# One weight chunk per attention tile, four feed-forward tiles prepared early, VectorE steps interleaved

### What is the reference?

```python
x = x + attention(layernorm(x), ctx, ctx, bias)      # 16 heads, 77 keys, softmax, output projection
h = block_quant(layernorm(x)) @ block_quant(w_fc).T + b_fc
h = gelu(h)                                          # 512 -> 2048
x = x + block_quant(h) @ block_quant(w_proj).T + b_proj   # 2048 -> 512

def block_quant(v):          # blocks of 32 along the contracted dimension
    e = floor(log2(max(abs(block))))
    return round(v / 2**(e - 3)) * 2**(e - 3)
```

### Which lines change?

The weight chunks are spread: chunk 1 is scanned by VectorE ahead of tile 0, and chunks 2 to 7 one in each of tiles 0 to 5. Feed-forward tiles 0 to 3 are prepared in attention tiles 4 to 7, and the transposed tiles 0 and 1 are made in tiles 5 and 6. The load of the bias of tile 2 goes behind the first chunk's transposes. In the feed-forward loop the VectorE steps of the input and of the hidden tile, and of the two halves, alternate, and for tiles 1 and 2 the bias matmuls that open the hidden banks are issued by halves, the second behind the first half's products.

```diff
-        WQ_AT = {1: (2,), 2: (3, 4), 3: (5,), 4: (6,), 5: (7,)}
-        NORM_AT = {4: (0,), 5: (1,)}
-        PREP_AT = {6: (0, 1), 7: (2,)}
+        WQ_AT = {0: 2, 1: 3, 2: 4, 3: 5, 4: 6, 5: 7}
+        NORM_AT = {3: 0, 4: 1, 5: 2, 6: 3}
+        PREP_AT = {4: 0, 5: 1, 6: 2, 7: 3}
+        T3_AT = {5: 0, 6: 1}
...
-            load_bias(2)
...
-                if c + 3 < TILES:
-                    load_bias(c + 3)
+                if c + 2 < TILES:
+                    load_bias(c + 2)
...
+            weight_maxima(1, 0)
+            weight_maxima(1, 1)
+            scale_weights(1)
             for t in range(TILES):
...
-                    if t == 0:
-                        weight_maxima(1, 0)
-                        normalize_o(t)
-                        weight_maxima(1, 1)
-                        scale_weights(1)
...
+                if t in PREP_AT:
+                    s = PREP_AT[t]
+                    maxima_x(s)
+                    exponents_x(s)
+                    constants_x(s)
+                    if s < DVE_X:
+                        sums_x(s)
...
+                if t in WQ_AT:
+                    weight_maxima(WQ_AT[t], 0)
+                normalize_o(t)
+                if t in WQ_AT:
+                    weight_maxima(WQ_AT[t], 1)
+                    scale_weights(WQ_AT[t])
...
             for t in range(1, TILES):
+                prep = 2 <= t < TILES - 2
                 if t >= 3:
                     result(t - 3)
-                if t + 2 < TILES:
+                if prep:
                     maxima_x(t + 2)
                     exponents_x(t + 2)
+                maxima_h(t, 0)
+                if prep:
                     constants_x(t + 2)
-                maxima_h(t, 0)
-                sums_half(t, 0)
+                exponents_h(t, 0)
+                constants_h(t, 0)
+                sums_h(t, 0)
                 if t == 1:
+                    sums_h(t, 1)
                     residual(TILES - 1)
                     stats2(TILES - 1)
                     moments2(TILES - 1)
                 maxima_h(t, 1)
-                sums_half(t, 1)
+                if t > 1:
+                    sums_h(t, 1)
+                exponents_h(t, 1)
+                constants_h(t, 1)
+                sums_h(t, 2)
+                sums_h(t, 3)
...
-            def start_hidden(t):
+            def start_hidden(t, halves):
 
-                at_least(pe, h_sum, 4 * (t - 1) + 2)
-                for k in range(4):
+                at_least(pe, h_sum, 4 * (t - 1) + 2 * max(halves))
+                for k in range(2 * min(halves), 2 * max(halves) + 2):
...
+                if t in T3_AT:
+                    transpose_xq(T3_AT[t])
...
-                if t == TILES - 2:
-                    transpose_xq(0)
...
             for t in range(1, TILES):
-                start_hidden(t)
+                start_hidden(t, (0,) if t <= 2 else (0, 1))
                 pe.wait_ge(xq_t_ready, t + 1)
                 hidden(t, 0)
                 hidden(t, 1)
...
                 if t + 1 < TILES:
                     transpose_xq(t + 1)
+                if t <= 2:
+                    start_hidden(t, (1,))
                 hidden(t, 2)
                 hidden(t, 3)
```

More of the change, by code:

```diff
@@ L171, in xattn_ffn @@
         U_PAIRS, AM_BANK = ((0, 1), (2, 3), (6, 7)), 5
-        T3_BANKS, D_BANKS, T4_BANKS = (0,) + (4,) * (TILES - 1), (4,) * (TILES - 2) + (2, 4), (3, 0)
+        D_BANKS, T4_BANKS = (4,) * (TILES - 2) + (2, 4), (3, 0)
+        T3_BANKS = (0, 0) + (4,) * (TILES - 2)
         ham_late = bank[AM_BANK][:, 0:NB]
@@ L450, in _ @@
             for t in range(TILES):
[L451 to L454, removed]
                 if t >= 2:
                     rstd2(t - 2)
+                if t in PREP_AT:
+                    quantize_x(PREP_AT[t])
+                if t in WQ_AT:
+                    quantize_weights(WQ_AT[t])
             def quantize_hidden(t, hf):
@@ L475, in _ @@
                     rstd2(TILES - 3 + t)
-                if t + 2 < TILES:
+                if 2 <= t < TILES - 2:
                     quantize_x(t + 2)
@@ L588, in _ @@
                     evacuate_q(1, g, g % 2)
-                if last:
-                    evacuate_xq(1)
                 if t == 0:
@@ L594, in _ @@
                     exponentials(t + 1, 2, 1)
-                for s in NORM_AT.get(t, ()):
-                    normalize2(s)
-                if t == TILES - 2:
-                    evacuate_xq(0)
+                if t in T3_AT:
+                    evacuate_xq(T3_AT[t])
+                if t in NORM_AT and t < TILES - 3:
+                    normalize2(NORM_AT[t])
                 if t >= 1:
@@ L602, in _ @@
                     exponentials(t + 1, 3, 1)
-                if t == TILES - 2:
-                    normalize2(2)
+                if t in NORM_AT and t >= TILES - 3:
+                    normalize2(NORM_AT[t])
             for t in range(1, TILES):
-                if t + 2 < TILES:
+                if 2 <= t < TILES - 2:
                     normalize2(t + 2)
@@ L753, in maxima_h, with exponents_h @@
                                         apply_absolute_value=True).then_inc(h_amax, 1)
-            def constants_h(t, hf):
+            def exponents_h(t, hf):
                 dve.wait_ge(h_amax, 2 * t + hf + 1)
@@ L758, in constants_h @@
                 nc.vector.tensor_scalar(bits, bits, EXPONENT, None, ALU.bitwise_and).then_inc(h_exp, 1)
+            def constants_h(t, hf):
                 dve.wait_ge(h_exp, 2 * t + hf + 1)
@@ L770, in sums_h @@
                                         spread(hmag[:, t % 2, k * XB:(k + 1) * XB], XB, BLOCK), ALU.add).then_inc(h_sum, 1)
[L772 to L775, removed]
             def result(t):
@@ L816, in _ @@
             lower_xn(QT + 3)
+            weight_maxima(1, 0)
+            weight_maxima(1, 1)
+            scale_weights(1)
             for t in range(TILES):
-                if t + 1 < TILES:
+                last = t == TILES - 1
+                if not last:
                     bias_added(t + 1, 0)
@@ L826, in _ @@
                     maxima(t + 1, 1)
-                    if t == 0:
-                        weight_maxima(1, 0)
-                        normalize_o(t)
-                        weight_maxima(1, 1)
-                        scale_weights(1)
-                else:
+                elif last:
                     stats2(t - 2)
                     moments2(t - 2)
[L835 to L839, removed]
-                    maxima_h(0, 0)
[L841 to L855, removed]
+                if t in PREP_AT:
+                    s = PREP_AT[t]
[4 more added lines that the diff above has]
+                        sums_x(s)
+                if last:
+                    maxima_h(0, 0)
+                    exponents_h(0, 0)
+                    constants_h(0, 0)
+                    sums_h(0, 0)
+                    sums_h(0, 1)
+                if t in WQ_AT:
+                    weight_maxima(WQ_AT[t], 0)
+                normalize_o(t)
+                if t in WQ_AT:
+                    weight_maxima(WQ_AT[t], 1)
+                    scale_weights(WQ_AT[t])
                 for g in Q_AT.get(t, ()):
                     lower_q(1, g, g % 2)
-                if t == TILES - 1:
-                    sums_half(0, 0)
+                if last:
+                    maxima_h(0, 1)
+                    exponents_h(0, 1)
+                    constants_h(0, 1)
+                    sums_h(0, 2)
+                    sums_h(0, 3)
                 if t >= 1:
@@ L862, in _ @@
                 lower_o(t)
[L863 to L868, removed]
             stats2(TILES - 2)
@@ L976, in transpose_xq @@
                 at_least(pe, y_ready, t - 3)
+                dst = bank[T3_BANKS[t]].bitcast(BF16)[:, 0:D]
                 for c in range(DC):
-                    last = nc.tensor.transpose(bank[T3_BANKS[t]].bitcast(BF16)[:, c * P:(c + 1) * P],
-                                               xq[:, t % 2, c * P:(c + 1) * P], ident_bf[:])
+                    last = nc.tensor.transpose(dst[:, c * P:(c + 1) * P], xq[:, t % 2, c * P:(c + 1) * P], ident_bf[:])
                 last.then_inc(t3_done, 1)
-            def start_hidden(t):
-                at_least(pe, h_sum, 4 * (t - 1) + 2)
-                for k in range(4):
+            def start_hidden(t, halves):
+                at_least(pe, h_sum, 4 * (t - 1) + 2 * max(halves))
+                for k in range(2 * min(halves), 2 * max(halves) + 2):
                     rows = slice(k * HD, (k + 1) * HD)
@@ L1062, in _ @@
                 if t >= 1:
+                    if t == TILES - 2:
+                        pe.wait_ge(xq_t_ready, 1)
                     if t + 1 < TILES:
@@ L1078, in _ @@
                             pe.wait_ge(wchunk_out[i][hf], 16 * (WCHUNKS // 4))
-                    pe.wait_ge(xq_t_ready, 1)
-                    start_hidden(0)
+                    pe.wait_ge(xq_t_ready, 2)
```

(11 more changed lines are left out.)

### What does the profiler show before the change?

The page is one execution under the profiler, slowest core; times in us unless marked ns, Lnnn a source line. Parts: engine busy times, 40 slices in busy tenths (PEclk is TensorE's granted clock), DMA queues, the critical chain, the costliest instruction groups (busy, mean ns, idle before and its releaser), DMA issues.

```text
span 209.7 us, 3939 instructions; the slowest of 8 cores (206.9 to 209.7 us)
## 1 busy us (share of the span) xinstructions
PE 184.8 (88%) x1032; PEld 129.8 (62%) x1032; DVE 160.8 (77%) x273; ACT 97.6 (47%) x244; POOL 137.2 (65%) x148
## 2 busy tenths in 40 slices
PE   5379999986799997999999679992999999999993
PEld 5369857876787976988888446760343343444451
DVE  2598377798952999989999948698888888887841
ACT  0062523796643816668677458243235254152130
POOL 2397104699969249999999917437498687656330
PEclk9855599997999999999999969998599999999999
DMA  6899998149599975998983210022223242372721
GB/s 131 250 323 330 317 278 256 31 137 264 153 178 281 213 170 110 201 230 266 216 176 52 68 36 2 0 52 50 55 50 77 60 113 53 100 139 63 153 83 67
DMA packets 42375, 30.30 MB, mean 145 GB/s; under 512 B 33535, under 2 KB 34675, under 8 KB 42355
## 3 DMA queue, kind: packets, MB, share of 16 engines
q1 hardware_dynamic: 42163, 29.98, 58.9%
q0 software_dynamic: 192, 0.08, 0.2%
HBM read 19.91 MB, written 2.12 MB: 105 GB/s over the span
## 4 chain that ended last, share of the span: by engine, by line
PE 37%; DVE 22%; POOL 18%; issue 15%; DMA 3%; ACT 2%; DVEq 1%; SPq 1%; POOLq 0%; ACTq 0%
POOL hid L389 9%; PE psum L1017 7%; PE psum L992 5%; POOL hq L392 4%; PE psum L1033 3%; PE psum L904 3%; PE psum L907 3%; DVE psum L752 3%; PE psum L911 3%; DMA x_all<-x 3%; DVE hid L769 2%; POOL hq L467 2%; DVE ham L752 2%; PE psum L894 2%; PE psum L1041 2%
## 5 line engine op out<-in xcount | busy, mean ns | idle before, releaser
L467 POOL TENSOR_TENSOR hq<-hid,hmag 128x512 bf16<-128x512 f32 x24 | 24.6, 1047 | 20.7 <-DVE hid L769 20.7
L389 POOL TENSOR_TENSOR hid<-hid,hmag 128x1024 f32<-128x1024 f32 x16 | 30.6, 1915 | 10.2 <-DVE hmag L710 10.2
L500 ACT ACTIVATE prob<-prob,nmx 128x77 f32<-128x77 f32 x128 | 34.2, 350 | 2.1 <-DVE nmx L670 2.1
L530 ACT ACTIVATE psum<-psum 128x512 f32<-128x512 f32 x32 | 18.6, 584 | 32.0 <-PE psum L992 32.0
L992 PE MATMUL psum<-wfc_t,xn 128*128 128x512 bf16 x128 | 33.1, 405 | 0.0
L392 POOL TENSOR_TENSOR hq<-hid,hmag 128x1024 bf16<-128x1024 f32 x16 | 30.7, 1918 | 2.3
L1017 PE MATMUL psum<-wpj_t,prob 128*128 128x512 bf16 x128 | 29.1, 379 | 0.0
L947 PE MATMUL psum<-pairs 124*128 124x66 f32 (+1 forms) x160 | 20.7, 271 | 1.1 <-DVE xn_lo L638 0.8
L992 PEld LDWEIGHTS psum<-wfc_t,xn 128*128 128x128 bf16 x128 | 12.3, 103 | 15.2 <-issue 5.0
L1017 PEld LDWEIGHTS psum<-wpj_t,prob 128*128 128x128 bf16 x128 | 12.5, 98 | 14.8
L947 PEld LDWEIGHTS psum<-pairs 124*128 124x128 f32 x160 | 19.4, 191 | 2.2 <-issue 2.0
(11 more groups left out here) (113 smaller groups left out, 367.1 us busy)
## 6 DMA issues: line engine op xcount, KB each, us to landing
bias_in<-bias SPq DMA_DIRECT2D x8, 616.0 KB, 6.2
hid<-w_fc SPq DMA_DIRECT2D x8, 512.0 KB, 9.6
hid<-w_proj SPq DMA_DIRECT2D x8, 512.0 KB, 5.5
x_all<-x SPq DMA_DIRECT2D x8, 256.0 KB, 7.9
out<-x_all SPq DMA_DIRECT2D x8, 256.0 KB, 2.3
wfc_t<-wk SPq DMA_DIRECT2D x1, 1024.0 KB, 8.9
wpj_t<-wq SPq DMA_DIRECT2D x2, 512.0 KB, 10.6
wfc_t<-wv SPq DMA_DIRECT2D x1, 1024.0 KB, 12.0
```

Source lines behind the costliest of these rows:

```text
L389: nc.gpsimd.tensor_tensor(w, w, magic, ALU.add).then_inc(wchunk_sum, 1)
L467: nc.gpsimd.tensor_tensor(by_block(hq[:, t % 2, part], XB), by_block(hid_slot[t % 3][:, part], XB), spread(hmag[:, t % 2, k * XB:(k + 1) * ...
L500: last = nc.scalar.activation(part, part, ACT.Exp, bias=nmx[:, t % 2, h:h + 1])
L530: nc.scalar.activation(u_bank(t, k), u_bank(t, k), ACT.Gelu).then_inc(gelu_ready, 1)
```

### How long did it take before?

| | before |
|---|---|
| median of 3 runs | 212.35 us |
| the profiled execution | 211.22 us |
| its span, slowest core | 209.7 us |
| busy: TensorE / VectorE / ScalarE / GpSimd | 184.8 / 160.8 / 97.6 / 137.2 us |
| the chain that ended last: TensorE / VectorE / GpSimd / issue | 37 / 22 / 18 / 15% |

### Did it help?

Slower: a run takes 3.1% more time than it did.

The kernel after takes 218.79 us (median of 4 runs, 217.66 to 220.05) beside 212.52 us for the kernel before in the same session: ratio 1.0313, 95% interval 1.0271 to 1.0356. It is slower by 3.1%, and lies above the predicted range. The profiled execution took 218.55 us; its slowest core, core 3, has a span of 216.9 us, against 209.7 before.

A forecast was written before the change was run, and what follows sets the result against it. Three engines were taken as full in the middle attention tiles, so gains must come from TensorE's two long waits and the feed-forward loop. Sum: 1 + 5 - 4 - 4 - 1.5 = -3.5, forecast 209.0 us, range 205.0 to 214.0.

The forecast's parts named there:

- the price of the early scan: Attention tile 0: two scans of 1.21 us and a constant ahead of the bias additions, some 3 us later, net plus 1.
- The constant: Attention tile 0: the step after chunk 1's two scans, counted with them in the some 3 us by which the tile ends later.
- The 2 us that were to come back in tile 2: Attention tile 2: about 2 of tile 0's 3 us return, as it loses one of two weight chunks.
- VectorE bounds tiles 4 and 5: Attention tiles 4 and 5: each holds a weight chunk and a preparation, 2 to 3 us a tile, plus 5 together.
- the gain in tile 6: TensorE's 3.04 us wait for GpSimd's rounding of tile 0 goes, with about 1 us of slow clock: minus 4.
- the feed-forward part: Feed-forward: minus 4 for the 4.19 us wait for hidden sums and its clock, minus 1.5 from VectorE's gaps in four tiles.
- two reasons given for the wait: The 4.19 us wait for hidden sums falls through earlier free banks and tile 3's preparation moved away; minus 4 with the clock.
- the prediction's other side: Strongest opposite case: VectorE bounds tiles 4 and 5, tile 0 waits longer; losses 11 us, not 6, about 214 us; slower 0.24.

### Why was the prediction wrong?

**The main cause, stated outright.** The change puts VectorE's scan of weight chunk 1 ahead of the bias additions of tile 1, and so ahead of the normalization of tile 0 that follows them. There a small step behind the scan, a mask over its maxima, is held for 4.50 us beside GpSimd. TensorE's transposes of tile 0 wait for that normalization: 8.80 us, where they waited 1.57 before, and the 7.2 us more are the two scans (2.33), the mask (4.50), one more small step (0.20) and the gaps between them. With the spreading of the chunks undone and all else as changed, the kernel took 211.1 us instead of 218.79; with only this scan moved behind the bias additions, and chunk 2's behind the normalization, it took 213.98. So 3.5 us (by the ratios to the kernel before) to 4.8 us (by the medians) of the 7.7 us that the spreading costs are this order. The rest stays while a second chunk, chunk 2, is scanned before tile 1: with the scan moved, TensorE waited 1.91 us in tile 1 for the bias additions behind chunk 2's steps, and that tile grew to 19.0 to 20.5 us from 17.6 to 17.9 on most cores, the longest where the clock fell a second time.

**The step that failed: the price of the early scan.** The prediction counted two scans of 1.21 us and a constant, "tile 0 ends some 3 us later", of which "about 2 come back in tile 2: plus 1". Tile 0 ended 7.2 us later, and tiles 1 to 3 together gave back 0.2 (+1.1, 0, -1.3). The two scans took 2.33 us together, as counted. Two other terms failed.

- The constant was priced at its length alone. Its first step, a mask over 128x64 numbers, took 4.50 us in the changed kernel, as it began 0.06 us after a GpSimd subtraction of 128x2048 that ran for 4.50. With that subtraction cut in four, the mask took 1.26 us. The rows for this were in the trace of the kernel before: the subtraction of 4.53 us, and a sum that took 2.22 us beside GpSimd and 0.69 alone. The prediction used that pair for tiles 4 and 5, and not for tile 0, where the scan moves to the start of GpSimd's longest instruction. In the kernel before, the mask met the last 0.24 us of it. The Trainium skill says of this, in "SBUF — State Buffer", section "Who interferes with whom", that a VectorE instruction in a mode that takes both ports, and a GpSimd instruction, hold the pair of SBUF ports that both use "for the whole instruction", and the one that comes second is blocked. No row shows in which mode the mask runs, but its times agree: 4.50 us beside 4.50, 1.26 beside a quarter.
- The 2 us that were to come back in tile 2 did not: with one chunk in place of two it took 14.35 us as before, so the second chunk had not set its length. Tile 3 gave back 1.3 us, and tile 1 lost 1.1.

**How much of it is the held mask alone is not settled.** Cutting the long subtraction shortened TensorE's wait to 6.41 us, but the time stayed at 218.67: on five of eight cores the granted clock was at half a second time, in tile 1 (0.50 from 65 to 70 us on the slowest), and this ate the gain, with chunk 2's two small steps, which took 3.5 us together beside GpSimd instead of 1.6. On the three cores without that fall, tile 1 was 3 us shorter than on the five. The cut subtraction together with a clock that stays up was not run.

**Right in kind, mis-sized: VectorE bounds tiles 4 and 5.** Predicted plus 5 us for the two, measured plus 3.0 and 3.8: the preparation's sum took 2.22 us in tile 4, and its constant 1.93 in tile 5, beside GpSimd, and TensorE waited 2.52 and 1.85 us for the normalization behind them.

**Wrong: the gain in tile 6.** The 3.04 us wait for GpSimd's rounding went, as predicted with minus 4, but tile 6 took 12.6 us as before. On the slowest core (core 3) the wait of tile 5 was followed by a granted clock of 0.74 over 124 to 137 us; on core 2, where it was 1.00, tile 6 took 11.5. So about 1 us was won where the clock stayed up, and none on the slowest core.

**Right in size: the feed-forward part.** Predicted minus 5.5 (4 for the wait of 4.19 us and the slow clock there, 1.5 for VectorE's filled gaps), measured minus 5.7 behind the transposes of tile 7, and minus 1.6 in tile 7. The shares fit as well: with the loop alone changed this stretch took 73.3 to 73.7 us on the cores, against 74.7 to 74.8 before, some 1.3 us less, and with the early preparations 69.2 to 69.3. Of the two reasons given for the wait, the half banks that come free earlier did not shorten it by themselves: with the loop alone changed it came back one tile later as 3.96 us, and the kernel took 211.06 us (ratio 0.998, 0.9947 to 1.0012), as attention tile 7 was longer on seven of eight cores. Whether its 1.3 us were won in the later tiles of the loop, as forecast, is not shown. The other reason, preparations that have left that stretch, holds: with them the wait is 1.22 us. But they cost in tiles 4 and 5 what they bring: with preparations and loop as changed and the chunks as before, the ratio is 0.995 (0.9907 to 0.9994).

Of the prediction's other side, the half on tiles 4 and 5 held. The other half, "tile 0 also waits for chunk 2 and for the bias that is loaded later", named the right tile with the wrong cause: VectorE's rows in tile 0 show neither of these waits. And its price, 214 us, was too low.

### What carries over to other kernels?

When a small VectorE step from SBUF to SBUF is moved, look up what GpSimd runs at the new place: here a step of 0.20 us took as long as GpSimd's instruction, 4.50. Work moved from a full stretch to an earlier one must be placed behind the step that TensorE waits for, not ahead of it: the same scan cost 3.5 to 4.8 us less there. And a wait of TensorE can cost more than its length, or be shortened for nothing (from 8.80 to 6.41 us here, at 218.67 us against 218.79), since the half clock behind it differs from core to core, and the slowest core counts.

### What did the runs show of the hardware?

- VectorE's small steps from SBUF to SBUF were held until the end of the GpSimd instruction beside them: the mask of 128x64 took 0.20 us with GpSimd idle, 4.50 beside an instruction of 4.50. Each small step is held anew: beside four pieces of 1.2 us, the mask took 1.26 and the step behind it 1.11. VectorE's reductions out of SBUF kept their length beside GpSimd (1.21 us for 128x1024, also beside the instruction of 4.53), and so did its bias additions with an input from PSUM (0.79 to 0.80, beside instructions of 1.9).
- The granted clock of TensorE was at half (1.2 of 2.4 GHz) behind the wait of 8.80 us. It can fall behind a short wait too, on some cores and not on others: in the kernel before, behind waits of 1.4 to 1.6 us, it was 0.58 to 0.65 over the next 4 us on five cores, where tile 1 took 16.8 to 17.0 us, and 1.00 on three, where it took 15.5 to 15.6. In some runs it fell a second time in the next tile, on some cores and not on others with the same program: tile 1 took 21.6 to 21.8 us on five cores and 18.6 to 18.7 on three, with the long subtraction cut. Filling the wait with 136 transposes kept the clock at full over the 4 us behind it on all eight cores, and on two of them it still fell to half later in tile 1.
